# A depthwise convolution as banded matmuls: rounded input in three contiguous copies instead of one strided tile

**Profiler page.** The page is one execution under the profiler, slowest core; times in us unless marked ns, Lnnn a source line. Parts: engine busy times, 40 slices in busy tenths (PEclk is TensorE's granted clock), DMA queues, the critical chain, the costliest instruction groups (busy, mean ns, idle before and its releaser), DMA issues.

```text
span 3050.3 us, 104640 instructions
## 1 busy us (share of the span) xinstructions
PE 2988.5 (98%) x45200; PEld 2142.2 (70%) x45200; DVE 2365.7 (78%) x4186; ACT 1228.2 (40%) x2594; POOL 1412.2 (46%) x1038
## 2 busy tenths in 40 slices
PE   7999999999999999999999999999999999999986
PEld 6977777777777777777777777777777777777741
DVE  6678777787777777877777777778787787787876
ACT  3544444434434444344443443444434434444310
POOL 4554444444444444454444444544444444444420
PEclk9999999999999999999999999999999999999986
DMA  4379999999999999999999999999999999999989
GB/s 137 122 229 284 279 282 282 276 285 278 280 282 282 281 278 283 275 286 280 278 285 275 284 284 276 284 276 283 280 281 283 275 285 280 280 282 279 285 233 320
DMA packets 156655, 828.80 MB, mean 272 GB/s; under 512 B 25408, under 2 KB 58176, under 8 KB 58176
## 3 DMA queue, kind: packets, MB, share of 16 engines
q1 hardware_dynamic: 156544, 827.73, 90.4%
HBM read 557.88 MB, written 269.75 MB: 271 GB/s over the span
## 4 chain that ended last, share of the span: by engine, by line
PE 95%; DMA 3%; SPq 1%; ACT 0%; DVE 0%; issue 0%; DVEq 0%; ACTq 0%
PE ps_conv L574 78%; PE ps_mix L592 15%; PE ps_mix L574 2%; DMA out_dram<-xres 1%; DMA out_dram<-xin 1%; DMA xin<-in_x_dram 0%; SPq L233 0%; DMA box_scratch<-Y 0%; DMA xres<-in_x_dram 0%; DVE xres L431 0%; SPq L249 0%; PE ps_mix L610 0%; SPq L240 0%; ACT Y L343 0%; PE ps_mix L606 0%; PE ps_mix L615 0%
## 5 line engine op out<-in xcount | busy, mean ns | idle before, releaser
L304 POOL TENSOR_TENSOR lo<-xT,hi 128x1088 fp32r<-128x1088 f32 (+1 forms) x512 | 1146.7, 2264 | 490.8 <-PE ps_conv L574 475.4
L327 ACT ACTIVATE hi<-xT 128x1088 fp32r<-128x1088 f32 (+1 forms) x512 | 542.8, 1091 | 1426.0 <-DVE xT L413 1426.0
L574 PE MATMUL ps_conv<-hi,whi 32*128 32x512 f32 x11904 | 893.7, 422 | 6.8 <-ACT hi L327 5.7
L574 PEld LDWEIGHTS ps_conv<-hi,whi 32*128 32x128 f32 x11904 | 639.7, 186 | 328.6 <-ACT Y L343 199.8
L574 PE MATMUL ps_conv<-hi,wlo 32*128 32x512 f32 x11904 | 855.1, 411 | 0.0
L574 PE MATMUL ps_conv<-lo,whi 32*128 32x512 f32 x11904 | 841.6, 407 | 0.0
L574 PEld LDWEIGHTS ps_conv<-lo,whi 32*128 32x128 f32 x11904 | 677.5, 186 | 112.6
L574 PEld LDWEIGHTS ps_conv<-hi,wlo 32*128 32x128 f32 x11904 | 662.7, 186 | 124.2
L312 POOL TENSOR_TENSOR wlo<-boxes,whi 128x160 fp32r<-128x160 f32 x512 | 261.4, 534 | 1022.4 <-PE ps_conv L574 992.6
L431 DVE SCALAR_TENSOR_TENSOR xres<-ps_mix,ob,xres 128x1024 f32<-128x1024 f32 x496 | 614.0, 1280 | 126.3 <-PE ps_mix L592 113.8
L405 DVE STREAM_TRANSPOSE xT<-xin 128x512 f32<-128x512 f32 (+1 forms) x1024 | 638.2, 661 | 0.0
(11 more groups left out here) (66 smaller groups left out, 309.8 us busy)
## 6 DMA issues: line engine op xcount, KB each, us to landing
xin<-in_x_dram SPq DMA_DIRECT2D x256, 1024.0 KB, 5.5
xres<-in_x_dram SPq DMA_DIRECT2D x496, 512.0 KB, 7.7
out_dram<-xres SPq DMA_DIRECT2D x496, 512.0 KB, 6.0
boxes<-box_scratch SPq DMA_DIRECT2D x256, 80.0 KB, 2.0
xin<-in_x_dram SPq DMA_DIRECT2D x16, 512.0 KB, 9.1
out_dram<-xin SPq DMA_DIRECT2D x16, 512.0 KB, 9.9
box_scratch<-Y SPq DMA_DIRECT2D x1, 1280.0 KB, 8.1
Y<-in_L_conv_b_dram SPq DMA_DIRECT2D x3, 0.2 KB
```

The lines of the kernel that those rows point to most:

```text
L304: nc.gpsimd.tensor_tensor(lo[:, G * a:G * z, 0:KW], xT[:, G * a:G * z], hi[:, t % 2, G * a:G * z, 0:KW].bitcast(f32), ALU.subtract).then_i ...
L327: nc.scalar.activation(hi[:, t % 2, G * a:G * z, 0:KW], xT[:, G * a:G * z], ACT.Copy).then_inc(hi_done, 1)
L574: last = mm(bank(c, par, mix), taps(w, c, par, r, s), windows(src, c, par, r, s), start=(k == 0), stop=(k == LAST))
```

**Starting point.**

| what | value |
|---|---|
| median of three runs | 3053.18 us (3051.62 to 3053.67) |
| the profiled execution | 3052.08 us, span 3050.3 us |
| TensorE matmuls, busy | 2988.5 us (98%) |
| VectorE, busy | 2365.7 us (78%) |
| ScalarE, busy | 1228.2 us (40%) |
| GpSimd, busy | 1412.2 us (46%) |
| DMA | 828.80 MB, mean 272 GB/s; 90.4% of 16 engines' span |

**Computes.**

```
xm  = dwconv(x, w7, b7, 3) + dwconv(x, w5, b5, 2) + dwconv(x, w3, b3, 1)   # per channel
y   = mean(xm over height and width)                                      # 16 x 64
y   = sigmoid(relu(y @ fc1_w.T + fc1_b) @ fc2_w.T + fc2_b)
out = einsum('nchw,oc->nohw', xm * y, w1x1) + b1x1 + x
```

**Modification.**

`hi` and `lo` get one copy for each of the three unit positions s (0, 2, 1), in which the 16 units of a row group lie side by side, row by row; `xT` is laid out row by row as well. A matmul's window is then one run of 512 elements, or of 496 for r = -1 and r = 2, where the row of zeros falls away and the output is narrowed instead. The rounds run through s first. `hi` has one buffer: ScalarE rounds two copies after round 23 of the pass before, and the third after its evacuations. ScalarE evacuates two banks and VectorE two; ScalarE sums VectorE's two from `Y` in a pass of its own. VectorE no longer reduces, and fetches x by even and odd units, between the transposes for the mix. The start of an image reads the sums after six rounds instead of four.

```diff
-        xT = sb("xT", [P, U * G, KW])
-        hi = sb("hi", [P, 2, U * G, SL], f32r)
-        lo = sb("lo", [P, U * G, SL], f32r)
+        xT = sb("xT", [P, G * KW * U])
+        hi = sb("hi", [P, 3, SET], f32r)
+        lo = sb("lo", [P, 3, SET], f32r)
...
+        def units(s):
+            return bass.AP(xT, s, [[G * KW * U, P], [U, G * KW], [2, JW]])
+        def copy_of(tile, s):
+            return tile[:, s].rearrange("p (v j) -> p v j", j=JW)
...
             def x_lo(t):
                 need(pool, conv_done, 4 * t)
-                for h, (a, z) in enumerate(PARTS):
-                    pool.wait_ge(hi_done, 2 * t + h + 1)
-                    nc.gpsimd.tensor_tensor(lo[:, G * a:G * z, 0:KW], xT[:, G * a:G * z],
-                                            hi[:, t % 2, G * a:G * z, 0:KW].bitcast(f32), ALU.subtract
+                for i, s in enumerate(SHIFTS):
+                    pool.wait_ge(hi_done, 3 * t + i + 1)
+                    nc.gpsimd.tensor_tensor(copy_of(lo, s), units(s), copy_of(hi, s).bitcast(f32), ALU.subtract
                                             ).then_inc(lo_done, 1)
...
+            def x_hi(t, shifts):
+                need(act, hi_used, t)
+                for s in shifts:
+                    act.wait_ge(tin_done, 6 * t + (6 if s == 1 else 4))
+                    nc.scalar.activation(copy_of(hi, s), units(s), ACT.Copy).then_inc(hi_done, 1)
...
+            def sums_of_two(t):
+                n, q = t // NQ, t % NQ
+                for c in range(2, NC):
+                    ch = NC * q + c
+                    act.wait_ge(vec_evac, 2 * t + c - 1)
+                    nc.scalar.activation(kept(ch, n % 2), kept(ch, n % 2), ACT.Copy, accum_out=sums[:, ch:ch + 1]
+                                         ).then_inc(sum_done, 1)
...
                 if t + 1 < NT:
                     w_hi(t + 1)
-                    x_hi(t + 1)
+                    x_hi(t + 1, SHIFTS[:2])
                 evacuate(t)
+                if t + 1 < NT:
+                    x_hi(t + 1, SHIFTS[2:])
+                sums_of_two(t)
...
-            units = [(r, s) for r in (0, 1, -1, 2) for s in range(3)]
-            slots = [(w, src, r, s) for w, src in ((whi, hi), (wlo, hi), (whi, lo)) for r, s in units]
+            slots = [(w, hi, r, s) for w in (whi, wlo) for s in SHIFTS for r in (0, 1, -1, 2)]
+            slots += [(whi, lo, r, s) for s in SHIFTS for r in (-1, 2, 0, 1)]
...
-            def windows(src, c, par, r, s):
-                size, off = (PER, 0) if src is lo else (2 * PER, par * PER)
-                first = 2 * s * SL + (KW, 0, SL, 1)[r + 1]
-                return bass.AP(src, 32 * c * size + off + first, [[size, 32], [4 * SL, JW], [1, KW]])
+            def windows(src, c, r, s):
+                a, n = {0: (0, RUN), 1: (RUN, RUN), -1: (RUN, INNER), 2: (JW, INNER)}[r]
+                return src[32 * c:32 * c + 32, s, a:a + n]
...
+                    if k in (0, 4, 8):
+                        pe.wait_ge(hi_done, 3 * t + k // 4 + 1)
                     if k == 12:
                         pe.wait_ge(wlo_done, 2 * t + 2)
-                    if k == 24:
-                        pe.wait_ge(lo_done, 2 * t + 2)
+                    if k in (24, 28, 32):
+                        pe.wait_ge(lo_done, 3 * t + (k - 20) // 4)
...
                 if conv:
-                    conv_slots(t, 0, True, 0, 4)
-                pe.wait_ge(evac_done, 3 * t)
-                pe.wait_ge(last_sum, t)
+                    conv_slots(t, 0, True, 0, 6)
+                pe.wait_ge(evac_done, 2 * t)
+                pe.wait_ge(sum_done, 2 * t)
```

More of the change, by code:

```diff
@@ L39, in conv_se_kernel @@
     U = 33
-    PARTS = ((0, 17), (17, 33))
     EDGE = RW * 8
     G = 2
-    SL = KW + 1
+    SHIFTS = (0, 2, 1)
+    SET = G * KW * JW
     SUB = 20 * CW
@@ L147, in conv_se_kernel @@
         wlo_done = sem("wlo_done")
-        wlo_used = sem("wlo_used")
+        hi_used = sem("hi_used")
         conv_done = sem("conv_done")
         evac_done = sem("evac_done")
-        last_evac = sem("last_evac")
-        last_sum = sem("last_sum")
+        vec_evac = sem("vec_evac")
+        sum_done = sem("sum_done")
         tz_done = sem("tz_done")
@@ L186, in res_use @@
             return v % 4, v // 4 + (0 if v % 4 > 1 else (NT - NQ) // 2)
-        xT_flat = xT[:, :, :].rearrange("p v k -> p (v k)")
+        def units(s):
+            return bass.AP(xT, s, [[G * KW * U, P], [U, G * KW], [2, JW]])
+        def copy_of(tile, s):
+            return tile[:, s].rearrange("p (v j) -> p v j", j=JW)
         def z_part(alt, b, h):
             a = (2 * b + h) * Q2
-            return (xT_flat if alt else zT)[:, a:a + Q2]
+            return (xT if alt else zT)[:, a:a + Q2]
         def kept(ch, odd):
@@ L309, in w_lo @@
                 pool.wait_ge(whi_done, 2 * t + 2)
-                need(pool, wlo_used, t)
+                need(pool, hi_used, t)
                 for put, box in ((middle, box_all), (sides, box_halves)):
@@ L314, in w_lo @@
                                             ALU.subtract).then_inc(wlo_done, 1)
-            pool.wait_ge(pads_zeroed, 5)
+            pool.wait_ge(pads_zeroed, 3)
             for t in range(NT):
@@ L339, in evacuate @@
                     act.wait_ge(tz_done, 4 * (t - NQ) + 4)
-                for c in range(NC - 1):
+                for c in range(2):
                     ch = NC * q + c
                     act.wait_ge(conv_done, 4 * t + c + 1)
-                    nc.scalar.activation(kept(ch, n % 2), bank(c, q % 2, n > 0).rearrange("p (j k) -> p k j", k=KW),
+                    nc.scalar.activation(kept(ch, n % 2), bank(c, q % 2, n > 0).rearrange("p (k j) -> p k j", k=KW),
                                          ACT.Identity, bias=cbias[:, ch:ch + 1], accum_out=sums[:, ch:ch + 1]
                                          ).then_inc(evac_done, 1)
+            def sums_of_two(t):
[5 more added lines that the diff above has]
+                                         ).then_inc(sum_done, 1)
             def gates(n):
@@ L351, in gates @@
                                          bias=fc2bd[:, h:h + 1]).then_inc(gate_done, 1)
-            act.wait_ge(pads_zeroed, 5)
+            act.wait_ge(pads_zeroed, 3)
             w_hi(0)
-            x_hi(0)
+            x_hi(0, SHIFTS)
             act.wait_ge(small_copied, 6)
@@ L382, in _ @@
             for ap in (edges[:, :, :, :].rearrange("p a r w -> p (a r w)"),
-                       hi[:, :, :, KW:SL].bitcast(f32).rearrange("p h v k -> p (h v) k"),
-                       lo[:, :, KW:SL].bitcast(f32),
                        whi[:, :, :].bitcast(f32).rearrange("p a e -> p (a e)"),
@@ L387, in _ @@
                 nc.vector.memset(ap, 0.0).then_inc(pads_zeroed, 1)
-            dve.wait_ge(pads_zeroed, 5)
+            dve.wait_ge(pads_zeroed, 3)
             def x_in(t, h):
@@ L392, in x_in @@
                     dve.wait_ge(x_loaded[t % 2], 16 * (t // 2) + 16)
-                need(dve, lo_done, 2 * t + h - 1)
-                a, z = PARTS[h]
+                need(dve, lo_done, 3 * t - 1 + h if t else 0)
                 if h == 0:
@@ L399, in x_in @@
                                               ).then_inc(edge_done, 1)
-                a, z = max(a, 1), min(z, U - 1)
+                u, count = (2, 15) if h == 0 else (1, 16)
                 for g in range(G):
-                    src = bass.AP(xin, t % 2 * RW * W + g * 4 * W + 8 * a - PAD,
-                                  [[2 * RW * W, P], [8, z - a], [W, 4], [1, 8]])
-                    dst = bass.AP(xT, (a * G + g) * KW, [[U * G * KW, P], [G * KW, z - a], [1, KW]])
+                    src = bass.AP(xin, t % 2 * RW * W + g * 4 * W + 8 * u - PAD,
+                                  [[2 * RW * W, P], [16, count], [W, 4], [1, 8]])
+                    dst = bass.AP(xT, g * KW * U + u, [[G * KW * U, P], [2, count], [U, KW]])
                     nc.vector.transpose(dst, src).then_inc(tin_done, 1)
                 if h == 0:
-                    need(dve, lo_done, 2 * t)
                     dve.wait_ge(edge_done, 2 * t + 2)
@@ L411, in x_in @@
                         src = bass.AP(edges, g * 4 * 8, [[2 * EDGE, P], [EDGE, 2], [8, 4], [1, 8]])
-                        dst = bass.AP(xT, g * KW, [[U * G * KW, P], [(U - 1) * G * KW, 2], [1, KW]])
+                        dst = bass.AP(xT, g * KW * U, [[G * KW * U, P], [U - 1, 2], [U, KW]])
                         nc.vector.transpose(dst, src).then_inc(tin_done, 1)
@@ L461, in gate_head @@
                 nc.vector.tensor_scalar(mean[:, :], ps_se[0:C, 0:1], 1.0 / HW, None, ALU.mult).then_inc(mean_done, 1)
-                dve.wait_ge(evac_done, 3 * NQ * n)
-                dve.wait_ge(last_evac, NQ * n)
+                dve.wait_ge(evac_done, 2 * NQ * n)
+                dve.wait_ge(vec_evac, 2 * NQ * n)
                 z_in(u, 0, 0, None)
@@ L476, in weights, with evacuate_two @@
                                             ).then_inc(w2_done, 1)
```

(61 more changed lines are left out.)

**Forecast.** TensorE was taken to set the pace from the second image on. From 3052 us, 173 us came off for faster rounds and 21 us was added for waits on the sums: 2900 us, between 2780 and 3065.

**Effect.** Run time went up by 8.5%.

The changed kernel takes 3312.77 us (median of four runs, 3304.33 to 3317.35); the kernel before took 3052.4 us beside it. The ratio is 1.0851, with a 95% interval of 1.0826 to 1.0875: 8.5% slower, where 2900 us was forecast.

What follows compares the result with a forecast made beforehand.

Steps and rivals of the forecast that it cites:

- a sum without VectorE: Whole step: 3052 - 173 + 21 = 2900 us, summed from TensorE's rounds and waits on ScalarE's copies and sums.
- The gain from contiguous windows: Convolution rounds: one run replaces 16 pieces, half the matmuls are narrower; 20 ns a round, 0.72 us a step, some 173 us.
- 16 for the pieces: Each convolution round: reading one run instead of 16 pieces of 32 elements saves an estimated 16 ns; no row isolates it.
- 4 for the narrower windows: Each convolution round: half the matmuls cut from 512 to 496 columns, 1.6% of the stream, about 4 ns.
- rounds slow down beside heavy DMA traffic: 254 ns a round in the first image, 266 later; taken as a hint that reading the stream limits rounds.
- the mix, which the prediction left at 1.90 us: Channel mix in each step: 1.90 us of the 11.48 us step, leaving 9.58 us for the 36 rounds.
- The waits named on the other side: Counted against the gain: about 1 us per step in the first image, and 21 us at later image starts.
- The sums at the head of an image: Start of each later image: the mean waits for the sums, 1.4 us, 15 times, 21 us.
- the single buffer and the third copy: After a pass: the rounded tile has no second buffer, and ScalarE has a third copy of about 1.07 us.
- TensorE was to wait about 1 us a step: First image: TensorE may wait about 1 us per step after a pass, which eats the gain there.
- The way to the slow side: Rounds limited by issuing eight instructions or weight loads: no gain, waits for third copy and sums, 3085 us; slower 0.23.

**Why the prediction was wrong.**

**The main cause.** In each step VectorE makes two small copies, of 40 and 24 elements per partition, that fetch the pixels at the borders of the image (the edge copies). The change puts them beside GpSimd's subtractions for `lo`, and also the two multiplications of the mixing weights by the gates at the head of each image. One of them that comes up while a subtraction runs is held until that subtraction ends. An edge copy took 898 ns in the mean instead of 218, a gate multiplication 2150 ns instead of 219. The transposes for the channel mix stand behind the copies, and TensorE waited: the mix of a step took 3.1 us in the mean instead of 1.9, some 290 us over 240 steps (an estimate). With the edge copies written as a reduction over one element, in the same place, the kernel went from 3313 to 3056 us; with the gate multiplications also written in a form that gives out a sum, in the same place, to 2968 us. These two edits change no layout of the data and no order, and take away 345 us, more than the whole loss of 260 us.

The Trainium skill, page "SBUF — State Buffer", section "Who interferes with whom", says that copies and multiplications by a scalar can enter a mode of VectorE that uses a pair of ports shared with GpSimd, that whoever comes first keeps the pair for the whole instruction, and that a reduction, or the multiplication that also writes its sum, does not contend. The traces agree: pairs of edge copies ended about 0.1 us after GpSimd's instruction in both kernels, the reduction took 180 ns and the form with a sum 232 ns beside the same subtractions. The ports themselves no run shows.

**The step that failed: a sum without VectorE.** The prediction added up TensorE's rounds and ScalarE's new copies and sums. For VectorE, 78% busy, it had no term, and gave no reason: it took for granted that its instructions keep their length when the change moves them. The change added three kinds of time to VectorE: the held copies (349 us), the held multiplications (62 us), and transposes that write with a step (661 to 1105 ns, 408 us in all). VectorE came to 94%, and the chain of a step ran through GpSimd's subtraction, the held copy, the transposes and the mix. The two held kinds made the loss: without them the kernel is faster than before, with the longer transposes still in it.

**The gain from contiguous windows: there, and near its size, but not for the reason given.** It was put at 20 ns a round, 16 for the pieces and 4 for the narrower windows. The 16 was an estimate from the reading that rounds slow down beside heavy DMA traffic, 254 ns in the first image and 266 later. That reading does not hold: the twelve rounds in the middle of a pass took 252 ns in the first image and 255 ns later, with the DMA share at 0.36 and 0.93; the rest of the difference stands in the first and last rounds of a pass, where it meets the mix. With the edge copies as reductions and the gate multiplications on ScalarE, the middle rounds took 227 ns in both stretches, 25 to 28 ns less, and a round over the whole pass 248 ns instead of 266. That 18 ns came out near 20 is in part luck. Within those middle rounds in the first image, the ones that still have 512 columns took about 230 ns, so most of the gain is the contiguous piece and not the cut columns.

**Where the rest of the gain went.** With the hold gone in this way the kernel takes 2960 us, 3.1% less than before, which lies inside the range given (2780 to 3065 us), 60 us above the 2900 us summed up. Over half of these 60 us is the mix, which the prediction left at 1.90 us and which takes 2.05 us in the median, some 36 us over 240 steps (an estimate): its weight loads still wait for VectorE's transposes, 64.5 us in all.

**The waits named on the other side: small.** The sums at the head of an image were to cost 21 us; the trace of the changed kernel shows 13.0 us of waiting for them. From the second image on, the single buffer and the third copy did not set the pace: they are in the kernel that takes 2960 us. In the first image, where TensorE was to wait about 1 us a step and so lose the gain, a step grew from 9.1 to 11.0 us in the changed kernel, through the chain of subtraction, held copy, transposes and rounding; with the copies freed it is 9.8 us, still above the kernel before, and its first twelve rounds take some 4.3 us there instead of 3.0, waiting for the rounded copies.

**The way to the slow side was put on the wrong engine.** It was given as TensorE limited by issue or weight loads, with nothing gained, at 3085 us. TensorE's rounds did get faster; the loss came from VectorE's instructions that the diff puts beside GpSimd's subtractions without changing them.

**The strided transposes cost less than they seem.** Laying `xT` out by units brought the transposes back to 655 ns, but ScalarE's copies then took 2098 ns instead of 1181 and GpSimd's subtractions 2960 ns instead of 2443, and the kernel took 3444 us with the held copies and 3177 us without. The 408 us on VectorE is mostly hidden once nothing is held: the kernel with the longer transposes takes 2960 us with VectorE 92% busy.

**What to carry to other kernels.**

When a change moves a VectorE instruction, look at what GpSimd does at the new moment, even for an instruction of 0.2 us: here a multiplication of 64 elements became ten times as long, because it was held until GpSimd's instruction ended. A short instruction with a mean far above its minimum in the trace, whose end falls on the end of an instruction of the other engine, is the sign; a copy as a reduction over one element, or a slot in which GpSimd is idle, takes the hold away. When a pass is longer in one stretch than in another, see first where in it the added time stands: here it stood at the ends of the pass, and not in the rounds that DMA traffic was thought to slow. And a sum for a change needs a term for every engine whose layout or order it touches, also for the ones that are off the critical path.

**What was not expected of the hardware.**

- An instruction on 64 elements took 2150 ns in the mean beside GpSimd, and 232 ns in the same place in the form that also sums.
- Transposes of 480 and 512 elements took 655 ns when they wrote runs of 32 and 1105 ns with a step of 33 elements between writes, with the same reads. ScalarE's copy of 1024 elements took 1181 ns with a read step of 2 elements and 2098 ns with one of 128. The Trainium skill, page "SBUF — State Buffer", section "Door 1: The DMA port swizzle", says that an access which crosses to a new 16-byte line pays a penalty; these rows agree that long steps cost, on reads and on writes.
- Around a wait of 5.13 us at the head of an image, TensorE's granted clock was 0.62 in the mean over 5 us and 0.87 over the next 12 us, though TensorE was busy in all of these 12 us. With the edge reduction alone, the mix behind such a wait ran at 0.50 (1.2 GHz) and took 3.83 us; with the wait down to 1.06 us it ran at 1.00 and took 2.11 us.
